# Rows joined by identity products and bent from the bank, and the first counts requested before the projection

**Profiler page.** The page is one execution under the profiler, slowest core; times in us unless marked ns, Lnnn a source line. Parts: engine busy times, 40 slices in busy tenths (PEclk is TensorE's granted clock), DMA queues, the critical chain, the costliest instruction groups (busy, mean ns, idle before and its releaser), DMA issues. The chain is left out here.

```text
span 5296.1 us, 80516 instructions
## 1 busy us (share of the span) xinstructions
PE 3844.8 (73%) x20188; PEld 2391.5 (45%) x20242; DVE 3410.1 (64%) x6968; ACT 1427.3 (27%) x3288; POOL 1425.5 (27%) x1385
## 2 busy tenths in 40 slices
PE   2678788887795666789666667849999377773576
PEld 0335443333344665434555534434444355552465
DVE  8997776766555777764677776740111366667798
ACT  2530000111022333112333313320110255552355
POOL 0430000000006777100777700000000377770000
PEclk7985699998896677789666678979999666666778
DMA  0000201122136666205666607938555355552441
GB/s 5 0 0 0 109 35 67 82 106 103 54 159 197 181 183 182 35 13 213 178 184 181 170 13 237 336 117 290 191 189 197 103 162 157 162 160 47 152 120 52
DMA packets 339212, 678.58 MB, mean 128 GB/s; under 512 B 49532, under 2 KB 239997, under 8 KB 316541
## 3 DMA queue, kind: packets, MB, share of 16 engines
q1 hardware_dynamic: 275421, 498.68, 27.9%
q0 software_dynamic: 63648, 178.14, 12.4%
HBM read 509.90 MB, written 166.75 MB: 128 GB/s over the span
## 5 line engine op out<-in xcount | busy, mean ns | idle before, releaser
L975 POOL DMA_INDIRECT g_e_got<-relation_table,g_e_idx x832 | 808.7, 972 | 722.6 <-issue 687.3
L975 POOL DMA_INDIRECT ga_e_got<-gat_table,ga_e_idx x416 | 470.6, 1131 | 1269.9 <-ACT ga_e_idx L895 1144.1
L1752 PE MATMUL psum<-adj_hot_s,adj_hot_d 128*128 128x512 bf16 (+1 forms) x2860 | 612.7, 373 | 113.7 <-issue 89.8
L1075 PE MATMUL psum<-g_e_wtd,g_e_hot 128*128 128x136 f32 x1664 | 546.0, 433 | 90.5 <-DVE g_e_wtd L1233 89.2
L1752 PEld LDWEIGHTS psum<-adj_hot_s,adj_hot_d 128*128 128x128 bf16 x2912 | 272.0, 101 | 454.8 <-issue 147.2
L1075 PE MATMUL psum<-ga_e_wtd,ga_e_hot 128*128 128x260 f32 x832 | 392.2, 601 | 115.9 <-DVE ga_e_wtd L1233 115.6
L1728 DVE TENSOR_SCALAR adj_hot_s<-adj_wide,adj_node 128x3200 bf16<-128x3200 f16 x416 | 435.7, 1047 | 0.2 <-issue 0.2
L1075 PEld LDWEIGHTS psum<-g_e_wtd,g_e_hot 128*128 128x128 f32 x1664 | 377.7, 283 | 113.4 <-DVE g_acc L1246 49.5
L1027 PE MATMUL psum<-g_q,g_e_hot_q 128*128 x2496 | 379.2, 277 | 63.9 <-DVE g_e_prod L1114 44.7
L2007 PE MATMUL psum<-ggn_adj_buf,ggn_M 128*128 128x512 f32 (+1 forms) x1050 | 403.7, 547 | 2.8 <-PEq L645 2.8
L1027 PEld LDWEIGHTS psum<-g_q,g_e_hot_q 128*128 128x128 bf16 x2496 | 287.8, 127 | 120.6 <-issue 69.3
(11 more groups left out here) (493 smaller groups left out, 6860.3 us busy)
## 6 DMA issues: line engine op xcount, KB each, us to landing
ggn_adj_buf<-adjacency_t SPq DMA_DIRECT2D x75, 1600.0 KB, 7.1
relation_table<-g_p_out SPq DMA_DIRECT2D x50, 1024.0 KB, 3.8
adjacency<-adj_cum SPq DMA_DIRECT2D x25, 1600.0 KB, 5.2
gd_ring<-adjacency_t SPq DMA_DIRECT2D x125, 320.0 KB, 3.0
g_e_hot_q<-by_dst_gather SPq DMA_DIRECT2D x208, 128.0 KB, 3.5
g_e_hot<-by_dst_scatter SPq DMA_DIRECT2D x52, 512.0 KB, 4.3
g_e_hot_p<-by_dst_gather SPq DMA_DIRECT2D x208, 128.0 KB
nb_cum<-adjacency SPq DMA_DIRECT2D x25, 1024.0 KB, 12.6
```

The costliest lines, as they stand in the source:

```text
L975: pool.indirect_dma_start(got[:, q, u, :], None, table[:, :], bass.IndirectOffsetOnAxis(ap=idx[:, q, u:u + 1], axis=0)).then_inc(s_got[q], 16)
L1075: pe.matmul(k.psum[:, SUM_BANK + u, 0:FW], hot[:, b, q * GRP + u, :], wtd[:, q, u, :], start=True, stop=True).then_inc(s_sum[u], 1)
L1752: last = pe.matmul(k.psum[:, b, 0:n], hot_d[:, h, u, :], hot_s[:, u % RING, at:at + n], start=False, stop=False, skip_group_check=True)
```

**Timings so far.**

| what | before |
|---|---|
| median time of 3 runs | 5292.96 us |
| the profiled execution's own time | 5297.89 us |
| its span | 5296.1 us |
| VectorE, 4836 to 4862 us | 23.00 of 26 us busy, granted clock of TensorE 0.53 |
| VectorE, 4862 to 4894 us | 25.73 of 32 us busy, granted clock 0.50 |
| TensorE, 4894 to 4921 us | 20.20 of 27 us busy, granted clock 0.88 |
| VectorE, 4921 to 4955 us | 28.85 of 34 us busy, granted clock 0.50, DMA share 0.86 |

**Task.**

```python
h1 = gat_conv(x, src, dst, W1, att_src1, att_dst1, b1, N)   # 4 heads of 64
h1 = h1.reshape(N, -1) + b1
h1 = jax.nn.elu(h1)
h2 = gat_conv(h1, src, dst, W2, att_src2, att_dst2, b2, N)  # 1 head of 128
out = h2[:, 0, :] + b2

def gat_conv(...):
    h = (x @ W).reshape(-1, H, C)
    s_src = jnp.sum(h * a_src[None], axis=-1)
    s_dst = jnp.sum(h * a_dst[None], axis=-1)
    e = jax.nn.leaky_relu(s_src[src] + s_dst[dst], NEG_SLOPE)
    m = jax.ops.segment_max(e, dst, num_segments=n_nodes)
    w = jnp.exp(e - m[dst])
    denom = jax.ops.segment_sum(w, dst, num_segments=n_nodes)
    alpha = w / denom[dst]
    return jax.ops.segment_sum(alpha[:, :, None] * h[src], dst, num_segments=n_nodes)
```

**Patch.** The joined rows are no longer made by VectorE. In `bend_and_turn`, which `gat` calls at its end, VectorE scales the sums and the node's own rows in chunks of four tiles, and TensorE multiplies each by the identity, one after the other into the same bank, which turns and adds them. ScalarE takes exp(bank + bias) from the bank; VectorE takes min(., 1) - 1 of that, and the larger of it and (bank + bias), written to `h_t`. The bias lies by feature and is loaded, with the second layer's weights, behind the stored rows, which come in seven loads. The ring of counts is set up ahead of the projection, and its first eight loads are requested in a block of their own before `linear`; four buffers of `dense_attention` share their room with `h_t`.

```diff
...
-                    sums = flat(out[:, :, :]).rearrange("p (t c) -> p t c", c=hw)
-                    dve.tensor_tensor(sums, parts[:, :, 0:hw], over_last(peaks[:, :], hw), ALU.mult)
-                    dve.wait_ge(s_h, 16)
-                    link(dve.tensor_tensor(mine, mine, over_last(own[:, :], hw), ALU.mult))
-                    link(dve.tensor_tensor(sums, sums, mine, ALU.add))
...
+        finish(outer, peaks, own, acc)
+
+
+def bend_and_turn(nc, k, n, W, heads, width, table, peaks, own, acc, h_t, w2):
+
+
+    s = k.s
+    NT = s.NT
+    hw = width // heads
+    parts = chunked(NT, 4)
+    with ExitStack() as ctx:
+        def sb(nm, shape):
+            return ctx.enter_context(nc.sbuf_tensor(f"{n}_{nm}", shape, F32))
+
+        def sem(nm):
+            return ctx.enter_context(signal(nc, f"{n}_{nm}"))
+
+        h = sb("h_again", [P, NT, width])
+        sums = sb("sums", [P, 2, 4, width])
+        both = sb("both", [P, NT * heads])
+        den = sb("den", [P, NT * heads])
+        b1 = sb("b1", [P, 2])
+        att = sb("att2", [P, 2, D])
+        prod = sb("prod2", [P, 2, D])
+        grown = sb("grown", [P, 2, 2, 512])
+        s_h = [sem(f"s_h{c}") for c in range(len(parts))]
+        s_b1, s_w2, s_peak, s_exp, s_ready, s_tr, s_grown, s_free, s_d, s_m = (sem(x) for x in (
+            "s_b1", "s_w2", "s_peak", "s_exp", "s_ready", "s_tr", "s_grown", "s_free", "s_d", "s_m"))
+        sums_in = acc[:, :].rearrange("p (t c) -> p t c", c=hw + 1)
+
+        def heads_of(x, c):
+            a, m = parts[c]
+            return over_last(x[:, a * heads:(a + m) * heads], hw)
+
+        with nc.Block() as block:
+            @block.sync
+            def _(sp):
+                rows = table.rearrange("(t p) c -> p t c", p=P)
+                for c, (a, m) in enumerate(parts):
+                    sp.dma_start(h[:, a:a + m, :], rows[:, a:a + m, 0:width]).then_inc(s_h[c], 16)
+                with nc.allow_non_contiguous_dma("a bias by feature; columns beside two scores"):
+                    sp.dma_start(b1[:, :], W["b1"].rearrange("(a p) -> p a", p=P)).then_inc(s_b1, 16)
+                    sp.dma_start(w2[:, :, 2:D + 2], W["W2"].rearrange("(a p) c -> p a c", p=P)).then_inc(s_w2, 16)
+                for side, name in ((0, "att_src2"), (1, "att_dst2")):
+                    sp.dma_start(att[:, side, :], row_bcast(W[name].rearrange("h c -> (h c)"))).then_inc(s_w2, 16)
+
+            @block.vector
+            def _(dve):
+                ch = Chain(dve, s_d)
+                link = ch.link
+
+                def scale(c):
+                    a, m = parts[c]
+                    mine = flat(h[:, a:a + m, :]).rearrange("p (t c) -> p t c", c=hw)
+                    to = flat(sums[:, c % 2, 0:m, :]).rearrange("p (t c) -> p t c", c=hw)
+                    if c >= 2:
+                        dve.wait_ge(s_tr, c - 1)
+                    dve.tensor_tensor(to, sums_in[:, a * heads:(a + m) * heads, 0:hw], heads_of(peaks, c),
+                                      ALU.mult).then_inc(s_ready, 1)
+                    dve.wait_ge(s_h[c], 16)
+                    dve.tensor_tensor(mine, mine, heads_of(own, c), ALU.mult).then_inc(s_ready, 1)
+
+                def bend(c):
+                    a, m = parts[c]
+                    dve.wait_ge(s_grown, c + 1)
+                    link(dve.tensor_scalar(grown[:, c % 2, :, 0:m * P], grown[:, c % 2, :, 0:m * P], 1.0, -1.0,
+                                           ALU.min, ALU.add))
+                    for half in range(2):
+                        last = dve.scalar_tensor_tensor(h_t[:, half, a * P:(a + m) * P],
+                                                        k.psum[:, 2 * (c % 4) + half, 0:m * P], b1[:, half:half + 1],
+                                                        grown[:, c % 2, half, 0:m * P], ALU.add, ALU.max)
+                    last.then_inc(s_free, 1)
+
+                link(dve.tensor_tensor(both[:, :], peaks[:, :], own[:, :], ALU.max))
+                dve.tensor_tensor(peaks[:, :], peaks[:, :], both[:, :], ALU.subtract)
+                dve.tensor_tensor(own[:, :], own[:, :], both[:, :], ALU.subtract).then_inc(s_peak, 1)
+                dve.wait_ge(s_exp, 1)
+                link(dve.tensor_tensor(den[:, :].unsqueeze(2), sums_in[:, :, hw:hw + 1], peaks[:, :].unsqueeze(2), ALU.mult))
+                link(dve.tensor_tensor(den[:, :], den[:, :], own[:, :], ALU.add))
+                link(dve.reciprocal(den[:, :], den[:, :]))
+                ch.mark(dve.tensor_tensor(own[:, :], own[:, :], den[:, :], ALU.mult))
+                link(dve.tensor_tensor(peaks[:, :], peaks[:, :], den[:, :], ALU.mult))
+                scale(0)
+                dve.wait_ge(s_b1, 16)
+                for c in range(1, len(parts)):
+                    scale(c)
+                    bend(c - 1)
+                bend(len(parts) - 1)
+                dve.wait_ge(s_w2, 48)
+                for side in range(2):
+                    link(dve.tensor_tensor(prod[:, :, :], w2[:, :, 2:D + 2], over_mid(att[:, side, :], 2), ALU.mult))
+                    link(dve.tensor_reduce(w2[:, :, side], prod[:, :, :], AX.X, ALU.add))
+
+            @block.scalar
+            def _(act):
+                act.wait_ge(s_peak, 1)
+                act.activation(peaks[:, :], peaks[:, :], ACT.Exp)
+                act.activation(own[:, :], own[:, :], ACT.Exp).then_inc(s_exp, 1)
+                act.wait_ge(s_b1, 16)
+                for c, (a, m) in enumerate(parts):
+                    act.wait_ge(s_tr, c + 1)
+                    if c >= 2:
+                        act.wait_ge(s_free, c - 1)
+                    for half in range(2):
+                        last = act.activation(grown[:, c % 2, half, 0:m * P], k.psum[:, 2 * (c % 4) + half, 0:m * P],
+                                              ACT.Exp, bias=b1[:, half:half + 1])
+                    last.then_inc(s_grown, 1)
+
+            @block.tensor
+            def _(pe):
+                for c, (a, m) in enumerate(parts):
+                    if c >= 4:
+                        pe.wait_ge(s_free, c - 3)
+                    pe.wait_ge(s_ready, 2 * c + 2)
+                    for half in range(2):
+                        for j in range(m):
+                            for side, x in ((0, sums[:, c % 2, j, :]), (1, h[:, a + j, :])):
+                                last = pe.matmul(k.psum[:, 2 * (c % 4) + half, j * P:(j + 1) * P],
+                                                 x[:, half * D:(half + 1) * D], k.ident[:, :],
+                                                 start=side == 0, stop=side == 1)
+                    last.then_inc(s_tr, 1)
+
+
+PER, RING, LOADS, BUF = 5, 36, 8, 3
+
+
+class Counts:
+
+
+    def __init__(self, nc, ctx, counts):
+        self.rows = counts.rearrange("(t p) c -> t p c", p=P)
+        self.n = counts.shape[0] // P
+        self.ring = ctx.enter_context(nc.sbuf_tensor("gd_ring", [P, RING, PER * P], F32))
+        self.s_in = [ctx.enter_context(signal(nc, f"gd_s_in{q}")) for q in range(LOADS)]
+
+    def ask(self, sp, g):
+        b, t = divmod(g, self.n)
+        if g >= LOADS:
+            sp.wait_ge(self.s_in[g % LOADS], 16 * (g // LOADS))
+        sp.dma_start(self.ring[:, g % RING, :], self.rows[t][:, b * PER * P:(b + 1) * PER * P])\
+            .then_inc(self.s_in[g % LOADS], 16)
...
-        low = sb("low", [P, BUF, WB])
-        power = sb("power", [P, BUF, WB])
-        grown = sb("grown", [P, BUF, WB])
-        w = sb("w", [P, BUF, WB])
+        low, power, grown, w = (work[:, j * BUF * WB:(j + 1) * BUF * WB].rearrange("p (a b) -> p a b", b=WB)
+                                for j in range(4))
...
-                for g in range(N):
-                    b, t = divmod(g, NT)
-                    if g >= LOADS:
-                        sp.wait_ge(s_in[g % LOADS], 16 * (g // LOADS))
+                for g in range(ahead, N):
                     if g >= RING:
                         sp.wait_ge(s_w, g - RING + 1)
-                    sp.dma_start(ring[:, g % RING, :], rows[t][:, b * WB:(b + 1) * WB]).then_inc(s_in[g % LOADS], 16)
+                    counts.ask(sp, g)
...
+        w2 = outer.enter_context(nc.sbuf_tensor("gat_w2", [P, 2, D + 2], F32))
+        work = outer.enter_context(nc.sbuf_tensor("gd_work", [P, 4 * BUF * PER * P], F32))
+        h_t = work[:, 0:2 * NP].rearrange("p (a b) -> p a b", b=NP)
         with ExitStack() as inner:
             def sb(nm, shape, dt, where=inner):
                 return where.enter_context(nc.sbuf_tensor(f"gat_{nm}", shape, dt))
 
-            o1 = sb("o1", [P, NT, f1], F32)
-            x_t = flat(o1[:, :, :])[:, 0:NP]
+            x_t = work[:, 0:NP]
             transpose_all(nc, k, "gat_xt", X, x_t)
+            def finish(inside, peaks, own, acc):
+                bend_and_turn(nc, k, "gat", W, W["att_src1"].shape[0], f1, table1, peaks, own, acc, h_t, w2)
+
             gat(nc, k, "ga", [x_t], W["W1"], W["att_src1"].shape[0], f1,
```

(78 more changed lines are left out.)

**Effect.** The kernel needs nearly the same time, 0.28% less.

The changed kernel takes 5276.02 us, the median of 9 runs (5268.58 to 5280.87); the kernel before, timed beside it, takes 5290.24 us (5287.25 to 5293.22). The ratio is 0.9972, with a 95% interval from 0.9962 to 0.9982: 14.2 us, or 0.27%, faster.

The account below looks back on a forecast made before the run. VectorE was taken to set the pace before the projection. Starting that 15 us earlier, less about 2.5 us for idle TensorE, plus at most 3.0 us from counts, netted 14 us: 5279 us, 8 in 10 between 5271 and 5287.

Parts of the forecast that it names:

- The projection 15 us earlier: After the first attention layer's edge sums: the projection was to start near 4889 us on the timeline, 15 us earlier.
- VectorE's work was put at 28 us: Between edge sums and projection: scalings 13.7, one pass about 3.5, thirteen bank reads 9 us; 28 with small instructions, seven chunks.
- the second chunk waits for the bias until about 4850: In the bending: the bias load is queued behind stored rows landing near 4848 us, so the second chunk waits until about 4850.
- The block of early requests, about 5 us: Just ahead of the projection: eight requests of 0.43 us each and two barriers, costing about 5 us.
- TensorE cold at the projection, 2.5 us: At the projection: TensorE will have been idle before it, which costs about 2.5 us.
- Counts in hand, at most 3.0 us: In the search after the projection: counts requested early save at most its 3.0 us of idle.
- the net of 14 us: Over the whole kernel: 14 us saved after the earlier projection, the cold TensorE and the counts in hand.
- The way to end slower: TensorE stays at the lower clock through products and projection, 46 and 23 us; kernel about 5301 us; slower had chance 0.05.

**Why the prediction was right, and where its sizes were off.**

**The main cause.** The change gains because VectorE, which paced the stage, has less to do: its busy time between the edge sums and the end of the bend fell from 48.7 to 31.8 us, as the join moved to products by the identity, and the bias add and most of the bend into two reads of the banks. With all of VectorE's passes kept, only cut into chunks so that loads and turns overlap, the kernel ran at 1.0000 of the time before (0.9991 to 1.0010). With the changed kernel's bend from the bank and only the early requests left out, it ran at 0.9958 (0.9942 to 0.9975). The start of the projection, 67.9 us after the edge sums before, is 62.8 with the passes kept and 43.6 with them gone: 19.2 of 24.2 us are the passes (in pieces they cost VectorE 5.8 us more than whole, which counts among the 19.2). Of the 5.1 us from overlap more than half was lost again at the projection, which took 14.34 us there instead of 11.45. The join is worth little of this: put back on VectorE, it kept VectorE 7.5 us longer at work, but the bend ended only 2.7 us later.

**The projection 15 us earlier.** It was forecast to start 15 us sooner and did so 18.5 us sooner (49.4 for 67.9 us). VectorE's work was put at 28 us and is 28.9: the two scalings in pieces took 15.4 instead of 13.7 us, the one pass that was left of the bend 4.4 instead of 3.5, and the reads of the banks, fourteen and not thirteen, 9.1 us as forecast; the allowance for small instructions made up most of the difference. What was mis-sized is the step that the second chunk waits for the bias until about 4850, that is 13.7 us after the edge sums: the bias came 11.5 us after them. With that the bending, score weights and all, ended at 44.7 instead of 47.5 us. So 2.2 of these 2.8 us are the bias's arrival. The wait itself, 5.9 us, was foreseen, and so was its reason, a bias queued behind the rows: with the bias asked for first, it landed in 2.1 us instead of 6.0, and the bending took 40.8 us.

**The block of early requests, about 5 us.** Right: the gap in which no engine computes is 4.6 us. With the block left out it is 0.5 us.

**TensorE cold at the projection, 2.5 us.** Right in size: TensorE was idle for 9.85 us before the projection, the granted clock was 0.81 instead of 1.00, and 100 passes took 14.06 instead of 11.45 us, 2.6 us more. With the block left out, after 5.7 us of idling, they took 12.9 us.

**Counts in hand, at most 3.0 us.** The bound held, but the net of 14 us counted on about 1.5 us of it, and there was nothing to save: the search over the first targets took 25.5 us in the kernel before, in the changed one, with the requests alone and without them. This step of the prediction failed: the 3.0 us of idle were some 0.1 us between each tile and the next, the same with and without counts in hand, and no waits for counts. So the second half of the change is a cost: added alone to the kernel before, it widened the gap before the projection by 4.8 us and the projection by 1.4, and the search started 4.5 us later (93.7 for 89.2; the steps ahead of it took 1.5 us less in that trace). With the requests left out of the changed kernel, the search started 6.6 us earlier, 5.0 of them from the gap and the slower projection.

**The sum.** 14 us were forecast and 14.2 measured, 5276.0 for 5279. In the traces the search starts 16.1 us earlier: 2 us better than forecast, as the projection's earlier start (18.5 for 15 us) outweighs the counts that saved nothing. The stretch from the search to the last layer normalization, with the same instructions, took 323.6 to 327.6 us in seven traces, so that the closeness of 14.2 to 14 us is partly luck, as two errors of opposite sign met. The 3 us between 5276 and 5279 are the kernel before, which took 5290.2 us in the runs beside the changed one and 5293.0 in the three runs that the forecast started from.

**The way to end slower** was that TensorE stays at the lower clock through products and projection. It did not: in the bending stage the granted clock was 0.85, and the 200 instructions took 27.5 us of TensorE's time. With fewer products it comes nearer: with the join put back on VectorE, which leaves TensorE half the products, the granted clock over the stage was 0.63, and with all of VectorE's passes kept, which leaves it 50 turns, 0.50.

**What to carry to other kernels.**

Where one engine paces a stage, count its passes over the data first and its waits second: cutting the same passes into overlapped pieces gave 5 us here, taking passes away from that form another 19. Read who paces the consumer before asking for data ahead: a search that runs tile after tile on VectorE gained nothing from counts in hand, and a block of its own for the requests puts their issuing on every engine's path. A pass moved to an engine that sits in the chain of a chunk returned less here than its busy time, 2.7 of 7.5 us.

**What the runs showed of the hardware.**

Eight requests issued in a block cost more than their issuing: TensorE, idle meanwhile, began the projection at a lower granted clock, and the same 100 instructions took 11.45 us after 0.94 us of idling, 12.85 to 12.92 after 5.7 and 14.06 after 9.85. The idling is not all of it: with VectorE's passes kept, TensorE had idled only 1.34 us, but its 50 turns before had run at a granted clock of 0.50, and the projection took 14.34 us; with the join put back on VectorE it took 13.52 after 10.65 us of idling.

A pass cut into seven pieces is dearer: 6.83 us whole and 7.7 us of busy time in pieces, though each piece overlaps the next a little (1.22 us long, 1.14 apart). VectorE's work in the stage, eight passes and some small steps, was 48.7 us with the passes whole and 54.5 with them in pieces.

Not all passes over 6400 columns cost the same: those with two tensors took 6.83 us, those with one tensor and a constant 3.49. The Trainium skill (VectorE: DVE Perf Modes, Mode 2×_2P) says that a float32 operation with a single tensor source can use both read ports and so run twice as fast, and that one with two tensors cannot; the trace agrees, with 6.83 and 3.49 us.

A load of 1 KB landed 6.0 us after its request behind 3.2 MB of rows, and 2.1 us after it ahead of them. The Trainium skill (DMA: Bandwidth & Descriptors, Queues, rings and completion order) says that each DMA engine takes the descriptors of a ring in their order; the two runs agree with that.
